# A recommendation tower: the piece loop reordered, Gram matmuls on half rows, a turned linear layer, and the bias of the embedded sums added on VectorE

### What is the reference?

```python
def tower(dense, sparse):
    x = layer_norm(dense @ Wd.T, gd, bd)
    y = layer_norm(einsum('bnd,ed->bne', sparse, Ws), gs, bs)
    y = einsum('bne,pn->bep', y, Wsi)
    y = swapaxes(layer_norm(y, gsi, bsi), 1, 2)
    T = concatenate([x[:, None, :], y], axis=1)
    Z = einsum('bnd,bmd->bnm', T, T)
    out = layer_norm(Z[:, TRIL_I, TRIL_J] @ Wl.T, gl, bl)
    return out * (arange(512) < 384)
z = tower(r_dense_t, e)
h = concatenate([z, r_dense_t], axis=1)
h = maximum(h @ W_top1 + b_top1, 0.0)
h = maximum(h @ W_top2 + b_top2, 0.0)
y = h @ W_top3
```

### Which lines change?

Step i now does `weigh(i)`, `embed(i-1)`, the block work, `mix(i)`, `turn(i+1)`, more block work and `interact(i-1)`. `weigh` multiplies each gathered row chunk by itself, on half of the array's rows (64), into two banks; VectorE's product is split in two accordingly. ScalarE's bias prefill is gone: VectorE adds the bias while it copies pY to an SBUF tile t1, which the square and the scaling read. The linear layer's output is turned (features on partitions) and made in two halves, one step apart; its squares are summed by a matmul with ones, so `turn_upper` and the copies behind it go. The scale and offset of the last normalisation are folded into the first top layer's weights and bias once. The dense branch's turning moves into step 0, other setup work to later steps. The diff, cut to its core (declarations, semaphores, and the layouts of pZ and of the answer are left out):

```diff
-        gram = sb("gram", [P, P])
+        gram = sb("gram", [P, D])
...
+        t1 = sb("t1", [P, PS, PJ])
...
-        def fold_step(k):
-            return PPB * k + PPB - 1 + 2
-
-        LAST = fold_step(NBLK - 1) + 4
-        WL_STEP, S_STEP, ROW_STEP = 2, 3, 4
+        def first_upper(k):
+            return PPB * (k + 1) + 1
+
+        LOOPS = first_upper(NBLK - 1) + 4
+        TURN_X, SHIFT, SINGLE, FOLD = 0, 2, 3, 4
...
-                n = len(piece_chunks(i))
-                for j in range(len(gathered[i])):
-                    w = D * min(2, n - 2 * j)
-                    got = mm(pV[:, P * j:P * j + w], rowsT[:, i % 2, P * j:P * (j + 1)], gram[:, P - w:P],
+                for n in range(len(piece_chunks(i))):
+                    j, h = n // 2, n % 2
+                    got = mm(pV[:, 512 * h + D * j:512 * h + D * (j + 1)],
+                             rowsT[D * h:D * (h + 1), i % 2, P * j:P * (j + 1)], gram[D * h:D * (h + 1), :],
                              start=True, stop=True)
...
-                pe.wait_ge(y_bias, i + 1)
+                if i >= 1:
+                    pe.wait_ge(t_bias, i)
                 for h in range(2):
                     got = mm(pY[:, 512 * h:512 * (h + 1)], wsg[D * h:D * (h + 1), :], uT[D * h:D * (h + 1), :],
-                             start=False, stop=True, skip_group_check=True)
+                             start=True, stop=True)
...
-            def linear(k):
-                pe.wait_ge(m_sb, k + 1)
-                for c in range(QC):
-                    mm(pM[:], zr[:, c, :], wg[:, c, :], start=c == 0, stop=False)
-                pe.wait_ge(n_sb, k + 1)
-                mm(pM[:], z9[:, samples(k)], w9c[:], start=False, stop=True).then_inc(l_done, 1)
-
-            def turn_upper(k):
+            def linear(k, part):
+
+                if part == 0:
+                    pe.wait_ge(m_sb, k + 1)
+                    pe.wait_ge(n_sb, k + 1)
+                for m in range(2 * part, 2 * part + 2):
+                    for c in range(QC):
+                        mm(pM[:, P * m:P * (m + 1)], wg[:, c, P * m:P * (m + 1)], zr[:, c, :], start=c == 0, stop=False)
+                    got = mm(pM[:, P * m:P * (m + 1)], w9c[:, P * m:P * (m + 1)], z9[:, samples(k)],
+                             start=False, stop=True)
+                got.then_inc(l_done, 1)
+
+            def squares_summed(k):
+
+                pe.wait_ge(l_sq, k + 1)
+                pe.wait_ge(z_fold, min(NPIECE, PPB * (k + 1) + 1))
+                for m in range(UO // P):
+                    got = mm(pZ[:, SIDE:SIDE + P], ones[:], usq[:, m, :], start=m == 0, stop=m == UO // P - 1)
+                got.then_inc(q_done, 1)
+
+            def first_layer(k):
                 pe.wait_ge(l_sb, k + 1)
-                for c in range(USED // P):
-                    got = nc.tensor.transpose(pM[:, P * c:P * (c + 1)], un[:, P * c:P * (c + 1)], ident)
-                got.then_inc(zT_done, 1)
-
-            def first_layer(k):
-                pe.wait_ge(zT_sb, k + 1)
-                NK = (USED + DENSE) // P
                 for m in range(H1 // P):
                     for c in range(NK):
-                        rhs = znT[:, c, :] if c < USED // P else dense_sb[:, c - USED // P, samples(k)]
+                        rhs = zn[:, c, :] if c < USED // P else dense_sb[:, c - USED // P, samples(k)]
...
+            def offsets_folded():
+
+                pe.wait_ge(w9_ready, 1)
+                pe.wait_ge(ld_w1, 16 * NK)
+                for m in range(H1 // P):
+                    for c in range(USED // P):
+                        got = mm(pM[:, m:m + 1], w1_sb[:, c, P * m:P * (m + 1)], view["bl"][:, c:c + 1],
+                                 start=c == 0, stop=c == USED // P - 1)
+                got.then_inc(fold_done, 1)
...
             dense()
-            dense_turned()
-            dense_sums()
+            turn(0)
             pe.wait_ge(gram_ready, 1)
-            for i in range(LAST):
-                if i < NPIECE:
-                    turn(i)
-                if 0 <= i - 1 < NPIECE:
-                    if i == 1:
-                        pe.wait_ge(wexp_ready, 1)
-                    mix(i - 1)
+            for i in range(LOOPS):
                 if i < NPIECE:
                     weigh(i)
-                for k in range(NBLK):
-                    if i == fold_step(k) + 1:
-                        relay(k)
-                    if i == fold_step(k) + 2:
-                        turn_upper(k)
-                    if i == fold_step(k) + 3:
-                        second_layer(k)
                 if 0 <= i - 1 < NPIECE:
                     if i == 1:
                         pe.wait_ge(wsg_ready, 1)
                     embed(i - 1)
-                if 0 <= i - 2 < NPIECE:
-                    if i == 2:
+                if i == TURN_X:
+                    dense_turned()
+                if i == SHIFT:
+                    shift_rows()
+                if i == SINGLE:
+                    single_rows()
+                if i == FOLD:
+                    offsets_folded()
+                for k in range(NBLK):
+                    if i == first_upper(k):
+                        if k == 0:
+                            pe.wait_ge(b1_ready, 1)
+                        relay(k)
+                    if i == first_upper(k) + 1:
+                        linear(k, 1)
+                    if i == first_upper(k) + 2:
+                        if k == 0:
+                            pe.wait_ge(w1_ready, 1)
+                        first_layer(k)
+                    if i == first_upper(k) + 3:
+                        if k == 0:
+                            pe.wait_ge(ld_w2, 16)
+                        second_layer(k)
+                if i < NPIECE:
+                    if i == 0:
+                        pe.wait_ge(wexp_ready, 1)
+                    mix(i)
+                if i + 1 < NPIECE:
+                    turn(i + 1)
+                if i == TURN_X:
+                    dense_sums()
+                for k in range(NBLK):
+                    if i == first_upper(k):
+                        if k == 0:
+                            pe.wait_ge(wg_ready, QC)
+                        linear(k, 0)
+                    if i == first_upper(k) + 1:
+                        squares_summed(k)
+                    if i == first_upper(k) + 3:
+                        answer(k)
+                if 0 <= i - 1 < NPIECE:
+                    if i == 1:
                         pe.wait_ge(xcol_sb, 1)
-                    interact(i - 2)
-                if i == S_STEP:
-                    shift_rows()
-                if i == ROW_STEP:
-                    single_rows()
-                for k in range(NBLK):
-                    if i == fold_step(k) + 1:
-                        if k == 0:
-                            pe.wait_ge(w9_ready, 1)
-                            pe.wait_ge(wg_ready, QC)
-                        linear(k)
-                    if i == fold_step(k) + 2:
-                        if k == 0:
-                            pe.wait_ge(ld_w1, 16 * (USED + DENSE) // P)
-                            pe.wait_ge(ld_w2, 16)
-                        first_layer(k)
-                    if i == fold_step(k) + 3:
-                        answer(k)
+                    interact(i - 1)
...
-            def biased(i):
-                if i >= 1:
-                    act.wait_ge(t_scaled, i)
-                a.copy(pY[:].rearrange("p (h n) -> p h n", h=2),
-                       bias[:].unsqueeze(1).to_broadcast([P, 2, SB * PJ])).then_inc(y_bias, 1)
-
             def squares(i):
-                act.wait_ge(y_done, i + 1)
+                act.wait_ge(t_bias, i + 1)
                 if i >= 1:
                     act.wait_ge(t_var, i)
-                a.activation(t2[:].rearrange("p s q -> p (s q)"), pY[:], ACT.Square).then_inc(t_sq, 1)
+                a.activation(t2[:].rearrange("p s q -> p (s q)"), t1[:].rearrange("p s q -> p (s q)"), ACT.Square).then_inc(t_sq, 1)
...
-            def upper_norm(k):
-                act.wait_ge(l_done, k + 1)
-                a.activation(ujunk[:], pM[:], ACT.Square, accum_out=uss[:]).then_inc(l_sq, 1)
-                act.wait_ge(l_sq, k + 1)
-                a.activation(usd[:], uss[:], ACT.Sqrt, bias=eps[:], scale=1.0 / UO).then_inc(l_std, 1)
-                act.wait_ge(l_inv, k + 1)
-                a.activation(un[:], pM[:, 0:USED], ACT.Copy, scale=urs[:]).then_inc(l_sb, 1)
-
-            def upper_turned(k):
-                act.wait_ge(zT_done, k + 1)
-                for c in range(USED // P):
-                    got = a.activation(znT[:, c, :], pM[:, P * c:P * (c + 1)], ACT.Identity,
-                                       bias=view["bl"][:, c:c + 1], scale=view["gl"][:, c:c + 1])
-                got.then_inc(zT_sb, 1)
+                a.copy(z9[0:64, samples(k)], pZ[0:64, SIDE:SIDE + P]).then_inc(n_sb, 1)
+
+            def upper_squares(k):
```

(178 more changed lines are left out.)

25 lines of the change are left out of this document (11 added, 14 removed).

### Where does the old version spend its time?

The page is one execution under the profiler, slowest core; times in us unless marked ns, Lnnn a source line. Parts: engine busy times, 40 slices in busy tenths (PEclk is TensorE's granted clock), DMA queues, the critical chain, the costliest instruction groups (busy, mean ns, idle before and its releaser), DMA issues.

```text
span 223.3 us, 4786 instructions
## 1 busy us (share of the span) xinstructions
PE 165.4 (74%) x2037; PEld 113.6 (51%) x2037; DVE 103.4 (46%) x201; ACT 87.3 (39%) x190; POOL 102.2 (46%) x108
## 2 busy tenths in 40 slices
PE   0765493919977599699494996994959879758484
PEld 0362362615543475497363553973555549553383
DVE  3269525565888536353554533535735334231000
ACT  3021514464434514645434246364333464410412
POOL 3778777777777777777777773000000000000000
PEclk9999959676995879999969796999667969969979
DMA  6410763111111111111111110000000000000000
GB/s 139 138 29 12 239 237 119 30 27 26 29 26 29 28 28 28 26 30 24 32 24 32 26 29 18 3 1 3 3 0 4 0 3 0 0 6 0 0 0 0
DMA packets 5943, 7.99 MB, mean 36 GB/s; under 512 B 2177, under 2 KB 3329, under 8 KB 5794
## 3 DMA queue, kind: packets, MB, share of 16 engines
q0 software_dynamic: 3328, 3.41, 7.8%
q1 hardware_dynamic: 2594, 4.27, 6.0%
HBM read 7.67 MB, written 0.00 MB: 34 GB/s over the span
## 4 chain that ended last, share of the span: by engine, by line
PE 62%; DVE 17%; ACT 13%; issue 5%; DMA 1%; SPq 1%; ACTq 0%
PE pY L289 11%; PE pM L343 9%; PE pV L265 9%; PE pM L327 7%; DVE T L642 5%; DVE tvar L636 5%; PE pU L279 4%; ACT t L484 4%; PE pM L319 4%; PE pM L351 3%; PE pZ L303 3%; ACT rowsT L461 2%; PE pY L401 2%; PE pR L254 2%; PE pM L329 2%
## 5 line engine op out<-in xcount | busy, mean ns | idle before, releaser
L237 POOL DMA_INDIRECT rows<-in_tables,idx x104 | 102.0, 981 | 34.3 <-issue 31.4
L265 PE MATMUL pV<-gram,rowsT 128*128 128x128 f32 (+1 forms) x112 | 20.4, 335 | 27.3 <-ACT rowsT L461 27.3
L265 PEld LDWEIGHTS pV<-gram,rowsT 128*128 128x128 f32 x112 | 17.3, 234 | 30.3 <-ACT rowsT L461 29.5
L636 DVE TENSOR_REDUCE tvar<-t 128x32 f32<-128x1024 f32 x16 | 19.5, 1220 | 23.3 <-ACT t L484 23.2
L617 DVE TENSOR_TENSOR prod<-pV,rows 128x448 f32<-128x448 f32 (+1 forms) x16 | 9.5, 591 | 43.0 <-PE pV L265 43.0
L477 ACT COPY pY<-bias 128x1024 f32<-128x1024 f32 x16 | 16.3, 1016 | 32.3 <-DVE T L642 25.2
L289 PE MATMUL pY<-uT,wsg 64*128 64x512 f32 x64 | 26.9, 931 | 0.0
L303 PEld LDWEIGHTS pZ<-T 128*32 128x32 f32 x1024 | 12.8, 128 | 21.4 <-issue 17.7
L279 PE MATMUL pU<-wexp,rows 128*64 128x192 f32 (+4 forms) x256 | 21.3, 311 | 2.4 <-DVE rows L629 2.4
L484 ACT ACTIVATE t<-pY 128x1024 f32<-128x1024 f32 x16 | 16.4, 1023 | 12.9 <-PE pY L289 12.9
L279 PEld LDWEIGHTS pU<-wexp,rows 128*64 128x64 f32 x256 | 18.0, 143 | 5.4 <-issue 5.2
(11 more groups left out here) (102 smaller groups left out, 193.5 us busy)
## 6 DMA issues: line engine op xcount, KB each, us to landing
rows<-in_tables,idx POOLq DMA_INDIRECT x104, 2.5
w_sb<-in_w SPq DMA_DIRECT2D x5, 256.0 KB, 4.4
wl_sb<-in_wl SPq DMA_DIRECT2D x1, 1024.0 KB, 4.7
dense_sb<-in_dense_t SPq DMA_DIRECT2D x1, 512.0 KB, 5.2
w_sb<-in_w SPq DMA_DIRECT2D x1, 512.0 KB, 4.0
const<-in_consts SPq DMA_DIRECT2D x1, 247.0 KB, 3.1
wsi_sb<-in_wsi_rows SPq DMA_DIRECT2D x1, 208.0 KB, 3.2
wd_sb<-in_wd_t SPq DMA_DIRECT2D x1, 128.0 KB, 5.0
```

Source lines behind the costliest of these rows:

```text
L237: pool.indirect_dma_start(out=rows[:, g, :], out_offset=None, in_=tables, in_offset=bass.IndirectOffsetOnAxis(ap=idx[:, g:g + 1], axis=0), ...
L265: got = mm(pV[:, P * j:P * j + w], rowsT[:, i % 2, P * j:P * (j + 1)], gram[:, P - w:P], start=True, stop=True)
L636: v.tensor_reduce(out=tvar[:], in_=t2[:], op=ALU.add, axis=AX.X).then_inc(t_var, 1)
```

### What were the times without the change?

| what | value |
|---|---|
| time, median of 3 runs | 223.55 us (223.08 to 227.86) |
| profiled execution, its own time | 225.11 us |
| its span in the trace | 223.3 us |
| granted TensorE clock, mean | 0.87 |
| PE matmul busy | 165.4 us (74%), 2037 instructions |
| PE weight load busy | 113.6 us (51%) |
| DVE busy | 103.4 us (46%), 201 instructions |
| ACT busy | 87.3 us (39%), 190 instructions |
| POOL busy | 102.2 us (46%), all in the first 60% of the span |
| chain that ended last | PE 62%, DVE 17%, ACT 13%, issue 5% |

### What did the forecast say?

The prediction took a dependent chain, not an engine, to bound the kernel. Middle minus 7.5, early stretch minus 2, start minus 4 and tail plus 2 gave 223.5 - 11.5 = 212 us, range 204 to 221.

### Did it help?

Change in run time: -7.7%.

The changed kernel takes 207.67 us (median of 4 runs, 205.90 to 209.09), the kernel before 224.81 us beside it. The ratio is 0.9235, with a 95% interval of 0.9104 to 0.9365: faster. Medians are over all runs, ratios over the fast ones alone (within 1.5% of the fastest of the same kernel). The profiled execution took 207.9 us, its span is 206.1 us.

The account below looks back on a forecast made before the run.

Parts of the forecast that it names:

- the middle: Embedding 5 to 15: 108.9 us before, forecast 101.5 from ten plain steps and three blocks, minus 7.5 us.
- the tail: End of the kernel: DVE add, squares summed by matmul and longer linear layer outweigh the dropped transpose, plus 2 us.
- the start: Up to embedding 0: dense normalisation and turning, beginning at 14.86 us, partly leave the start, minus 4 us.
- the early stretch: Embedding 0 to 5: 51.3 us before, forecast 49 from five 9.4 us steps and 2 us exposed setup, minus 2.
- The DVE add: Each step: adding the bias on VectorE puts 1.25 us onto the loop-carried chain, estimated from another DVE operation's 1.22 us.
- The shorter Gram: Each step: the change shortens the Gram matmuls on the chain; no size given.
- Ten plain steps: Embedding 5 to 15: plain steps of 9.4 us each, slightly longer than the 9.0 us before.
- The three blocks: Embedding 5 to 15: each block adds about 2.5 us instead of about 7, its matmuls running while DVE and ACT normalise.
- The strongest counter-case: The 5.6 us window fails to hold the matmuls and the add costs 1.25 us sixteen times: about 229 us; slower, 0.08.

Follow-up runs that it names:

- late interaction with the add: The changed kernel with the interaction, and the fold and block work behind it, one step later again, DVE add kept: 204.47 us, no ratio given.

### Why was the prediction right, and where its terms were off?

The forecast was 212 us, the kernel takes 207.67 us, faster as forecast. The mechanism was right: block work left the chain, and a plain step paid for it. The sizes of its terms were not, and that the sum came within 5 us is partly luck: the middle came out 11.3 us better than forecast and the tail 1.8 better, the start and the early stretch 7.4 us worse.

**The main cause.** The new order lets TensorE do mix, turn and a block's matmuls while VectorE and ScalarE normalise. In the middle of the kernel a block's work added about 10 us to the chain before (about 29 for three) and adds 0.7 after (2.2 for three), while a plain step went from 8.0 to 8.9 us. With the first top layer alone moved out of that window, the changed kernel takes 226.93 us in place of 207.67, and the whole gain is gone. With the order changed (and the half-row Gram), but the old linear layer and ScalarE's bias prefill kept, the kernel takes 207.64 us against 224.6 us before in the same group of runs: 17 us by the medians, 12 to 13 by the ratio of 0.9433 (0.9312 to 0.9553).

**The three parts together.** Medians in us; the first row has the old Gram, the others the new one, which makes no clear difference (205.87 us with the old one in the changed kernel):

| | bias prefilled by ScalarE | bias added by VectorE |
|---|---|---|
| old order, old linear layer | 224.81 | 213.58 |
| new order, old linear layer | 207.64 | 217.63 |
| new order, turned linear layer | 199.22 | 207.67 |

Down the left column the order is worth 17 us and the turned layer 8; the add then costs 8.5. The parts are not independent: in the right column, with the add in place, the new order by itself is 4 us slower than the old one, and only with the turned layer, 10 us, does it come out 6 us ahead. Both the new order and the add took the prefill off the chain, which may be why their gains do not add up. Each step is a difference between groups of runs and is sure to a few us only.

**The DVE add costs in the new order and pays in the old one.** The prediction put the add on the chain of a step as 1.25 us, and set against it the prefill and the copy of rowsT that leave the chain, for a step 0.4 us longer in sum. It missed that in the new order the prefill would have been free, as it runs beside the interaction and the Gram matmuls. With the prefill plain steps take 7.6 us, with the add 8.9. How much the add costs in all is less sure than the 8.5 us of the medians: in the middle, at full clock in both kernels, it is 3.8 us in ten steps, as the steps with relay or first layer take about as long either way (9.9 and 8.9 us with the add, 9.7 and 9.2 with the prefill); the early stretch differs by 7.5 us, but there the kernel with the add ran at the lower clock, and another kernel with the add and the old Gram took only 3.1 us more than the one with the prefill. In the old order the copy of rowsT stood behind scaling and prefill; there the add frees it, and plain steps fall from about 8 to 6.4 us.

**The shorter Gram** that the prediction counted did not come: 14 half-row instructions take 1.10 us, as the 8 full-row ones do.

**The middle stretch: minus 7.5 us predicted, minus 18.8 measured.** Ten plain steps were put at 9.4 us and are 8.9; that is 5.0 of the 11.4 us by which the stretch beat the forecast. The 9.4 us rests on a step of 9.0 us in the kernel before, which is that of its early stretch, with an embedding of 2.0 us at half clock (1.0 at full clock); in its middle the plain step took 7.8 to 8.1 us, so the plain step grew by 0.9 and not by 0.4. With a plain step put too long, a block's share came out too small, 7 us in the prediction where it was about 10 in this stretch. The three blocks were to add 2.5 us each and add 2.2 together, since the window of a plain step holds the first layer whole and the turned linear layer in halves; that is 5.3 us more. The last step, without Gram, is 1.1 us shorter. The clock, which the prediction did not speak of, is 1.00 in this stretch after the change and was 0.89: in the old order, TensorE kept busy with useless matmuls (0.98) gained 4.9 us in this stretch, so the clock is a part, not the cause.

**The early stretch: minus 2 us predicted, plus 2.4 measured.** Two steps took 12.8 and 13.0 us. In the first, VectorE works off about 5 us of one-time weight preparation ahead of the piece's own work, while TensorE is busy 1.42 of 6 us; in the second, TensorE is at half clock and the one-time fold of offsets takes 5.3 us (2.8 at full clock). The prediction allowed 2 us for all exposed setup. Four other kernels with the same preparation had the clock back before the fold, and there the second of these steps took 8.6 to 10.0 us; one of them is the changed kernel but for the old Gram, and its early stretch took 49.4 us, the predicted 49. So about 4 us of this miss are, by the traces, the clock in one step. Spreading the preparation took 1.9 us off the first step and left the second at 12.4. In the changed kernel, the one with the old Gram and the one with useless matmuls in the gap, the clock fell behind a time in which TensorE stood nearly idle (at 53, 53 and 60 us). Why it was back at 60 us with the old Gram and only at 77 us in the changed kernel stays open.

**The start: minus 4 us predicted, minus 1.0 measured.** The dense branch's turning did leave TensorE's start. VectorE now expands the mixing weights (3.40 us) before the dense statistics, which begin at 17.99 us where they began at 14.86, but the first Gram still begins 3.5 us earlier, at 20.22 in place of 23.73. Most of that is lost again before embedding 0: this Gram runs at half clock (1.95 us in place of 1.12), and the next piece's turn and the dense branch's sums (L391) now stand ahead of the embedding. The chain of the changed kernel:

```profile
14.59 3.40 DVE wexp L786 x13
17.99 0.81 DVE xstat L715 x4
...
20.22 1.95 PE pV L267 x14
...
27.18 0.87 PE pR L257 x3
28.05 1.58 PE pM L391 x2
```

This account is read from the trace, not tried.

**The tail: plus 2 us predicted, plus 0.2 measured.** The added operations are there, but the last first layer ran at full clock, 4.75 us in place of 6.38 us.

The strongest counter-case, 229 us if the window did not hold the matmuls, did not come about. Two runs show that it could have: with the old linear layer, which overfills the window in one step of each block, the same kernel takes 217.63 us, and with the first layer outside the window 226.93.

Best of all kernels is the changed one with ScalarE's prefill, 199.22 us, 11% less than before (ratio 0.8936, 0.8856 to 0.9017).

### What carries over to other kernels?

Price an operation by what waits behind it in the order where it will stand, not by its duration: by the medians the same 1.22 us add made the old order about 10 us faster and the new one about 9 us slower. When several parts change at once, try each with and without the others, as the gain of one can hide the loss of another. Where engines pass a piece around in a chain, count how much of the bound engine's work fits into its wait, and cut larger operations so that they fit.

### What did the runs show of the hardware?

TensorE's clock stayed at 0.50 to 0.53 of full for 23 us with TensorE busy 22.7 of them by the profile; the Trainium skill's page "TensorE: Matmul & The Clock Gate", Part 1, says that activity releases the throttle, and the trace does not agree over this stretch. In the kernel with the old Gram the clock fell at the same time, 53 us, behind the same gap, and was back at 60 us.

Runs of one kernel differed by up to 8 us (late interaction with the add, 199.86 to 207.80 us), the fastest at a mean granted clock of 0.948 and the slowest at 0.892.

In float32 a matmul with one column is no cheaper than one with 128: at full clock the 24 one-column instructions of the fold start 113 ns apart, the 40 instructions of the first layer with 128 columns 114 ns apart, each with its own 128 columns of weights. At half clock the one-column instructions start 214 ns apart.
